# Group mean taken off v's weight columns instead of off each tile's y

**Profile.** The page is one execution under the profiler, slowest core; times in us unless marked ns, Lnnn a source line. Parts: engine busy times, 40 slices in busy tenths (PEclk is TensorE's granted clock), DMA queues, the critical chain, the costliest instruction groups (busy, mean ns, idle before and its releaser), DMA issues.

```text
span 159.3 us, 3258 instructions
## 1 busy us (share of the span) xinstructions
PE 152.0 (95%) x1115; PEld 118.9 (75%) x1115; DVE 129.3 (81%) x283; ACT 76.4 (48%) x171; POOL 69.2 (43%) x77
## 2 busy tenths in 40 slices
PE   5979899999999999999999999899899999999992
PEld 2356588789979568957786868578588888888991
DVE  0697999998877678769797999899966999756784
ACT  3467997587113151435335252536537557473310
POOL 2467244774973300545372746347599430000000
PEclk9999999999999999999999999999999999999999
DMA  4999302804000000000000000000000000001104
GB/s 141 312 364 321 131 0 74 327 3 132 0 4 0 0 0 4 0 0 0 4 2 4 2 0 4 0 0 4 4 0 4 0 0 0 0 0 52 51 33 134
DMA packets 7008, 8.41 MB, mean 53 GB/s; under 512 B 448, under 2 KB 5712, under 8 KB 6992
## 3 DMA queue, kind: packets, MB, share of 16 engines
q1 hardware_dynamic: 6816, 8.13, 15.3%
q10 hardware_dynamic: 176, 0.07, 0.3%
HBM read 7.15 MB, written 1.05 MB: 51 GB/s over the span
## 4 chain that ended last, share of the span: by engine, by line
PE 85%; DVE 5%; DMA 3%; ACT 2%; issue 1%; POOL 1%; SPq 1%; ACTq 0%
PE bank L1154 26%; PE bank L1182 13%; PE bank L1210 9%; PE bank L1254 5%; PE bank L1278 5%; PE bank L1334 5%; PE bank L1222 5%; PE bank L1225 4%; DMA raw<-in_L_ffn_up_w 3%; PE bank L1291 2%; PE bank L1237 2%; PE bank L1270 2%; PE bank L1324 1%; PE bank L1108 1%; PE bank L1311 1%
## 5 line engine op out<-in xcount | busy, mean ns | idle before, releaser
L1154 PE MATMUL bank<-hh,up_r 128*128 128x512 f32 x92 | 25.5, 400 | 0.1
L1154 PE MATMUL bank<-hh,gate_r 128*128 128x512 f32 x92 | 25.6, 401 | 0.0
L1182 PE MATMUL bank<-down_r,fhi 128*128 128x256 f32 x96 | 24.2, 290 | 0.0
L337 POOL TENSOR_TENSOR grstd<-gve,neg_half 128x16 f32<-128x16 f32 x8 | 23.3, 2915 | 0.8 <-POOL gve L333 0.2
L1182 PE MATMUL bank<-down_r,flo 128*128 128x256 f32 x96 | 23.4, 282 | 0.0
L794 DVE TENSOR_TENSOR sc<-bank,msk 128x512 f32<-128x512 f32 x32 | 20.7, 682 | 0.1
L453 ACT ACTIVATE gact<-bank,vec 128x512 f32<-128x512 f32 x24 | 16.3, 685 | 8.5 <-PE bank L1154 7.6
L1154 PEld LDWEIGHTS bank<-hh,up_r 128*128 128x128 f32 x92 | 16.8, 188 | 4.2 <-issue 0.5
L461 ACT ACTIVATE fhi<-fuse 128x512 fp32r<-128x512 f32 x24 | 14.6, 625 | 10.8 <-DVE fuse L737 10.8
L1154 PEld LDWEIGHTS bank<-hh,gate_r 128*128 128x128 f32 x92 | 16.9, 189 | 3.8 <-ACT gate_r L402 0.2
L1182 PEld LDWEIGHTS bank<-down_r,fhi 128*128 128x128 f32 x96 | 18.1, 188 | 1.0 <-issue 0.6
(11 more groups left out here) (89 smaller groups left out, 288.3 us busy)
## 6 DMA issues: line engine op xcount, KB each, us to landing
raw<-in_rotation SPq DMA_DIRECT2D x1, 1536.0 KB, 7.2
out<-xt SPq DMA_DIRECT2D x8, 128.0 KB, 2.0
raw<-in_L_ffn_down_w SPq DMA_DIRECT2D x2, 384.0 KB, 8.0
wqkv<-in_L_attn_w_qkv SPq DMA_DIRECT2D x1, 768.0 KB, 9.0
xt<-in_L_attn_x SPq DMA_DIRECT2D x2, 256.0 KB, 3.5
xt<-in_L_attn_x SPq DMA_DIRECT2D x1, 512.0 KB, 6.4
raw<-in_rotation SPq DMA_DIRECT2D x1, 512.0 KB, 3.6
raw<-in_L_ffn_gate_w SPq DMA_DIRECT2D x1, 384.0 KB, 6.9
```

Of the source, the lines that this page charges most:

```text
L337: pool.tensor_tensor(grstd[:, c % 2], gve[:, :], neg_half[:, :], ALU.pow).then_inc(grstd_done, 1)
L1154: mm = pe.matmul(dst[:, :], wr[m][:, k * I + i * P:k * I + (i + 1) * P], half[:, k, g % NG, :], start=(k == 0 and half is hhi), stop=(k == ...
L1182: mm = pe.matmul(downs[d][:, 0:C], half[:, g % NG, i, t * P:(t + 1) * P], wr["down"][:, i * C:(i + 1) * C], start=(i == 0 and half is fhi) ...
```

**Old kernel.**

| what | before |
|---|---|
| median of 3 runs | 160.75 us (160.12 to 160.98) |
| profiled execution, its span | 159.3 us |
| TensorE busy | 152.0 us, 95% |
| VectorE busy | 129.3 us, 81% |
| ScalarE busy | 76.4 us, 48% |
| GpSimd busy | 69.2 us, 43% |
| share of the chain that ended last | TensorE 85%, VectorE 5%, DMA 3%, ScalarE 2% |
| VectorE, reduction to gsum (L815), 8 times | 3.4 us, 422 ns each |
| VectorE, subtraction to gd (L819), 8 times | 3.4 us, 421 ns each |
| ScalarE, square (L512), 8 times | 3.3 us, 416 ns each |
| VectorE, waits for the square (L827 on L512) | 4.1 us in 5 waits |
| granted TensorE clock | full in every slice |

**Reference program.**

```python
q, k, v = jnp.split(x @ w_qkv, 3, axis=-1)      # x: layernormed, 1024 x 256
q, k = _xpos(q), _xpos(k)                       # then split in 16 heads of 16
scores = jnp.einsum('bhtd,bhsd->bhts', q, k) * D ** (-0.5) * mask
y = jnp.einsum('bhts,bhsd->bhtd', scores, v)
yg = y.transpose(0, 2, 1, 3).reshape(B * T, H, D)
mu = jnp.mean(yg, axis=-1, keepdims=True)
var = jnp.var(yg, axis=-1, keepdims=True)
yn = (yg - mu) / jnp.sqrt(var + EPS)
yn = yn.reshape(B * T, C) * gn_weight + gn_bias
out = (jax.nn.silu(x @ w_g) * yn) @ w_proj
```

**Patch.** The value projection's weight columns are centred per head once, on VectorE, in SBUF, before the first value projection. As y is linear in v within a head, y then has mean zero over each head. The two VectorE operations per tile go. ScalarE squares y straight from PSUM and copies it to gd, and both stand ahead of the copy of the next y in ScalarE's program. VectorE's scaling now waits for that copy, and the first projection of v waits for the centred weights.

```diff
-            def square(c):
-                act.wait_ge(gd_done, c + 1)
+            def take_y(c):
+
+                act.wait_ge(y_turned, c + 1)
                 if c >= 1:
                     act.wait_ge(gvar_done, c)
-                nc.scalar.activation(gsq[:, :], gd[:, c % 2], ACT.Square).then_inc(gsq_done, 1)
+                nc.scalar.activation(gsq[:, :], b_turned_y[c][:, 0:C], ACT.Square).then_inc(gsq_done, 1)
+                if c >= 2:
+                    act.wait_ge(gn_done, c - 1)
+                nc.scalar.activation(gd[:, c % 2], b_turned_y[c][:, 0:C], ACT.Copy).then_inc(gd_done, 1)
...
             copy_qk(2)
+            take_y(0)
             copy_y(1)
             copy_v(2)
             for c in range(2, 5):
-                square(c - 2)
                 copy_h2(c + 2)
                 copy_v(c + 1)
                 affine(c - 2)
                 copy_qk(c + 1)
+                take_y(c - 1)
                 copy_y(c)
...
-            def group_mean(c):
-                dve.wait_ge(y_turned, c + 1)
-                if c >= 1:
-                    dve.wait_ge(gd_done, c)
-                dve.tensor_reduce(gsum[:, :], per_head(b_turned_y[c][:, 0:C]), AX.X, ALU.add).then_inc(gsum_done, 1)
-                dve.wait_ge(gsum_done, c + 1)
-                if c >= 2:
-                    dve.wait_ge(gn_done, c - 1)
-                dve.scalar_tensor_tensor(out=per_head(gd[:, c % 2]), in0=gsum[:, :].unsqueeze(2).to_broadcast([P, H, D]),
-                                         scalar=-1.0 / D, in1=per_head(b_turned_y[c][:, 0:C]),
-                                         op0=ALU.mult, op1=ALU.add).then_inc(gd_done, 1)
+            def center_values():
+
+                wv = wqkv[:, :, 2 * C:3 * C].rearrange("p k (h d) -> p k h d", h=H)
+                dve.wait_ge(wqkv_in, 16)
+                dve.tensor_reduce(wsum[:, :, :], wv, AX.X, ALU.add).then_inc(wsum_done, 1)
+                dve.wait_ge(wsum_done, 1)
+                for k in range(KC):
+                    last = dve.scalar_tensor_tensor(out=wv[:, k], in0=wsum[:, k].unsqueeze(2).to_broadcast([P, H, D]),
+                                                    scalar=-1.0 / D, in1=wv[:, k], op0=ALU.mult, op1=ALU.add)
+                last.then_inc(wv_done, 1)
...
             def group_norm(c):
                 dve.wait_ge(grstd_done, c + 1)
+                dve.wait_ge(gd_done, c + 1)
...
             tile_stats(NT + 2)
             mean_var(NT + 2)
+            center_values()
             rotate_parts(0)
...
                 gated(c - 2)
-                group_mean(c - 1)
                 norm_tile(NT + c + 3)
...
             def project_vg(c):
                 pe.wait_ge(h2_done, c + 1)
                 if c == 0:
-                    pe.wait_ge(wqkv_in, 16)
+                    pe.wait_ge(wv_done, 1)
```

More of the change, by code:

```diff
@@ L172, in macaron @@
         yT = sb("yT", [P, 2, KC, P])
-        gsum = sb("gsum", [P, H])
+        wsum = sb("wsum", [P, KC, H])
         gd = sb("gd", [P, 2, C])
@@ L243, in macaron @@
             sem(n) for n in ("sc_done", "sc_masked", "y_done", "kv_done", "kvm_done", "state_done"))
-        yT_done, y_turned, gsum_done, gd_done, gsq_done, gvar_done, gve_done, grstd_done, gn_done = (
-            sem(n) for n in ("yT_done", "y_turned", "gsum_done", "gd_done", "gsq_done", "gvar_done", "gve_done",
+        yT_done, y_turned, wsum_done, wv_done, gd_done, gsq_done, gvar_done, gve_done, grstd_done, gn_done = (
+            sem(n) for n in ("yT_done", "y_turned", "wsum_done", "wv_done", "gd_done", "gsq_done", "gvar_done", "gve_done",
                              "grstd_done", "gn_done"))
@@ L596, in _ @@
                 copy_qk(c + 1)
+                take_y(c - 1)
                 copy_y(c)
-            square(3)
             copy_h2(7)
@@ L602, in _ @@
             copy_qk(6)
-            square(4)
+            take_y(4)
             copy_y(5)
@@ L609, in _ @@
             c, j0 = NT - 1, NG * NI
-            square(c - 2)
+            take_y(c - 2)
             split_h(2, 0)
@@ L614, in _ @@
             low_h(2, 1)
-            square(c - 1)
+            take_y(c - 1)
             copy_y(c)
-            square(c)
+            take_y(c)
             silu(j0)
@@ L948, in _ @@
             mask_kv(1)
-            group_mean(0)
             mask_scores(1, 3)
@@ L983, in _ @@
             mean_var(16)
-            group_mean(4)
             mean_var(17)
@@ L1003, in _ @@
             norm_tile(18)
-            group_mean(5)
             norm_tile(19)
@@ L1016, in _ @@
             group_norm(c - 2)
-            group_mean(c)
             group_var(c)
```

**Predicted.** The prediction took TensorE to bound the kernel. The 0.12 + 0.22 us of two late transposes and about 0.06 us in each of four others, near 0.6 us, could come back, giving 160.1 us, range 159.4 to 160.8.

**Effect.** Change in run time: -0.36%.

The changed kernel takes 160.02 us (159.66 to 160.62, 20 runs) against 160.60 us (160.12 to 161.97, 20 runs) for the kernel before (its 160.75 us above are three of these). The ratio is 0.9964, with a 95% interval of 0.9952 to 0.9977: faster by 0.36%, 0.58 us.

What follows compares the result with a forecast made beforehand.

Steps and rivals of the forecast that it cites:

- the gain is only what TensorE waits for others: Attention stage: TensorE runs matmuls almost unbroken, so work off VectorE is worth only TensorE's small waits for it.
- near 0.6 us could come back: TensorE in attention: two late transposes and four ahead of them can together give back near 0.6 us.
- two late transposes of the normalized y: Two passes of the attention loop: they take 0.34 and 0.44 us, 0.22 unheld; 0.12 + 0.22 us can come back.
- four transposes ahead of them: TensorE, ahead of the two late transposes: about 0.06 us can come back in each.
- the late transposes came from VectorE: Attention loop: VectorE's 8.9 us pass holds 1.05 us of waiting for ScalarE's square, which the change removes.
- the 6.7 us taken off VectorE: VectorE, eight tiles: the reduction and the subtraction, 0.42 us each, go; 6.7 us of busy time.
- the one-time centring of the weights costs nothing: Before the first rotation: about 1.5 us on VectorE, 1.15 idle there; 0.35 delays rotated q and k, ready 0.5 early.
- the 0.51 us round trip through the affine step: Before the transpose of y in the sixth tile: TensorE to ScalarE's affine step and back, 0.51 us; it stays.
- ScalarE can carry eight copies: ScalarE gets eight copies of some 0.4 us; it idles half the time and waits over 1 us for y.
- The way to slower: First q, k, v projections: a longer weight reduction makes TensorE wait about 1 us, 161.3 us; slower by over 0.5%: 0.06.

Runs made afterwards that it cites:

- the fourth, with square and copy both late: The changed kernel with its square and copy to gd put back behind the next copy of y in the attention loop: 160.35 us, ratio 0.9991 to the kernel before.

**Why the prediction was right.**

The main cause first. The kernel gained because the square of y was issued ahead of ScalarE's copy of the next y, which waits for TensorE, and not because VectorE lost work. With that one move alone (four of the eight tiles), and both mean operations still on VectorE, the kernel took 159.67 us, a ratio of 0.9953 (0.9937 to 0.9970) to the kernel before; the whole change has 0.9964 (0.9952 to 0.9977).

- That the gain is only what TensorE waits for others: right. VectorE's busy time fell from 129.3 to 124.2 us, and the kernel's time by 0.58 us. With idle operations of the same shapes put back on VectorE, so that it was busy 130.2 us, the ratio was still 0.9968 (0.9954 to 0.9982).
- That near 0.6 us could come back, 0.34 of it at two late transposes of the normalized y and about 0.06 in each of four transposes ahead of them: right in size and place. Two passes of the loop went from 8.89 and 8.99 us to 8.64 us each, 0.60 us, and the transposes of the normalized y from 0.34 and 0.44 to 0.22 us. Only two of the four others are transposes, those of h (0.28 and 0.27 us, now 0.22); the other two are the products of keys and values for the state (0.51 us, now 0.45). TensorE's attention stretch shrank by 0.63 us, and the 39.21 us behind it did not change.
- That the late transposes came from VectorE, whose pass held a 1.05 us wait for the square, and that the earlier place removes it: right, but for 0.1 us. ScalarE runs its program in order, and the square stood behind a copy that waits for TensorE's next product. VectorE then ran without a gap from the sum of squares to the scaling, so what it made in between, the rotated q and k among it, was late with it. The scaling also needs GpSimd's root. In the first of the two passes both were there together (the root ended at 82.21 us, the scaling began at 82.24); in the second the root ended at 91.19 and the scaling began at 91.23, some 0.1 us behind VectorE's own pace (the two instructions ahead started 0.33 us apart, the scaling 0.45 us behind the last of them), so that part of the 0.44 us is GpSimd's. With the square alone put back there, and the mean still taken off the weights, the waits came back (8.89 and 9.01 us a pass) and the ratio was 1.0018 (1.0006 to 1.0030), though VectorE had the 0.84 us per tile less. The Trainium skill, PSUM — Partial Sum Buffer, section "Engine vs sequencer instructions", says that ScalarE's queue is strictly first in, first out. The trace of that run agrees: ScalarE stood 1.12 us at the copy with the square's input ready.
- What of the change gives the gain: the prediction named the 6.7 us taken off VectorE, a square that no longer waits for VectorE, and the square's earlier place side by side, and did not part them. This was its loose step. The earlier place is enough: in the run with that move alone the square still waited for VectorE's subtraction, and VectorE's wait for it was 0.16 us instead of 1.05. The removal showed no gain within intervals of about 0.15% each way; what it freed became idle time, 0.77 us a pass of waiting for GpSimd and 0.76 us for TensorE.
- That the one-time centring of the weights costs nothing: right. It held VectorE for 1.37 us (45.54 to 46.91; the reduction 0.65 us where 0.7 was put), and the first rotation started 0.18 us after its projection ended where it was 0.04 before, 0.14 us later; 0.35 was put. TensorE transposed the rotated q and k 4.91 us after it began the projection, against 4.92 before.
- That the 0.51 us round trip through the affine step stays: right, it is 0.51 us in the chain of both.
- That ScalarE can carry eight copies: right. They took 406 ns each, and in the loop the copy of the next y started 0.08 us after its product was done, in both kernels.
- The way to slower, a long reduction over the weights that makes TensorE wait 1 us once (161.3 us), did not happen: the reduction took 0.65 us, and TensorE took up its first rotated q and k no later than before.

The time that was likeliest, 160.1 us, is 0.08 us from the measured one. Such closeness is partly luck, as single executions of the changed kernel lie between 159.66 and 160.62 us.

**What to carry to other kernels.**

When the chain of waits is one engine back to back, add up that engine's late starts before pricing a change: here they came to 0.6 us, and 5.1 us taken off another engine gave no more. Then follow each late start back to the first instruction that had its input and did not run; in this kernel it stood in a program behind an instruction that waited, and moving it gave all of the gain without the rest of the change. When a change both removes work and moves an instruction, test each alone. The Trainium skill, Perfetto Trace Analysis, section "Optimization Strategy", advises to find the gaps on the engine that matters and what ends them, and to make that start sooner; this case bears it out: TensorE's late starts in two passes, 0.60 us, led back by way of VectorE's 1.05 us wait to ScalarE's square, and an earlier square removed them.

**What the runs showed of the hardware.**

In these traces TensorE's first ordinary group of matmuls (128 rows by 128 columns) after the scores, which are matmuls on 32 rows in four row groups, takes about 0.2 us longer, and the trace shows no wait before it. The chain of waits of the changed kernel:

```profile
67.66 1.91 PE bank L1209 x4
...
85.99 1.07 PE bank L1253 x16
87.07 1.06 PE bank L1333 x4
...
98.11 0.22 PE bank L1197 x2
98.33 0.86 PE bank L1333 x4
```

The output projection (L1333) takes 1.06 us behind the scores (L1253) and 0.86 us behind a transpose (L1197). The projection of q and k (L1209) takes 1.91 us in the one place where it stands right behind the products of scores and values, which are matmuls on 32 columns, and 1.72 us in its seven other places. The output projection's matmuls take these 1.06 us behind the scores in the kernel before and in three of the four experiments; in the fourth, with square and copy both late, they take 1.10 us, where they also waited for the copy to gd. The Trainium skill, TensorEngine Tiling (Array Packing), section "Key Properties", says that a change of the tiling mode drains TensorE. The 0.2 us would fit that; that it is the drain is not shown, as no run here varied the tiling.

GpSimd's power of -0.5 took 603 ns on 128x1, 1.37 us on 128x4 and 2.93 us on 128x16 in the changed kernel. It is the longest single instruction between the square and the scaled y.
